# Ternary feed-forward weights made in the projection stage, with reordered moments and roots in the feed-forward loop

### What is the reference?

```python
def _attn(x, W_Q, W_K, W_V, W_O):         # projections, rotary turn, 16 causal heads
    Q, K, V = proj(W_Q), proj(W_K), proj(W_V)
    ...
    return jnp.einsum('bsd,ed->bse', out, W_O)

def _weight_quant(w):
    scale = 1.0 / jnp.clip(jnp.mean(jnp.abs(w)), 1e-05)
    return jnp.clip(jnp.round(w * scale), -1.0, 1.0) / scale

def _act_quant(x):
    scale = 127.0 / jnp.clip(jnp.max(jnp.abs(x), axis=-1, keepdims=True), 1e-05)
    return jnp.clip(jnp.round(x * scale), -128.0, 127.0) / scale

def _bitlinear(x, w):
    return jnp.einsum('bsi,oi->bso', _act_quant(x), _weight_quant(w))

def _ffn(x, w_gate, w_up, w_down):        # 256 -> 1024 -> 256
    gate = jax.nn.silu(_bitlinear(x, w_gate))
    return _bitlinear(gate * _bitlinear(x, w_up), w_down)

h = h + _attn(_layernorm(h), W_Q, W_K, W_V, W_O)
h = h + _ffn(_layernorm(h), w_gate, w_up, w_down)
```

### What was edited?

- The three feed-forward matrices are loaded, summed, scaled, limited and rounded in `queries_keys_values`: ScalarE sums the magnitudes (after turn 1), scales (after turn 3) and rounds (after turn 5); VectorE inverts the means (after turn 1) and limits (after turn 3); TensorE adds over partitions after turn 1. The results are written to DRAM in BF16 (512 KB each), and read back at the start of `bitlinear_ffn`. The scales stay in SBUF.
- On VectorE, `add_projection(t + 2)` stands ahead of `multiply(t)`.
- The limits to -128 and 127 behind the rounding of activations are gone, in `round_x` and in `multiply`.
- On GpSimd, `root(t + 2)` stands ahead of `finish(t - 1)`.

```diff
-        def all_turns(engine, turn):
+        def all_turns(engine, turn, *extras):
 
             pairs = (PAIRS - 3) // 2
-            with engine.Fori(0, pairs) as i:
+            for k, extra in enumerate(extras):
+                turn(2 * k, 0)
+                turn(2 * k + 1, 1)
+                extra()
+            with engine.Fori(len(extras), pairs) as i:
...
+            gate_up = args["ffn_gu"].rearrange("(c p) n -> p c n", p=P)
+            for k in range(2):
+                sp.dma_start(wf[:, k, :].rearrange("p (c n) -> p c n", c=2),
+                             gate_up[:, :, k * 1024:(k + 1) * 1024]).then_inc(part_in[k], 16)
+            sp.dma_start(wf[:, 2, :].rearrange("p (c n) -> p c n", c=8),
+                         args["ffn_down"].rearrange("(c p) n -> p c n", p=P)).then_inc(part_in[2], 16)
+            for k in range(3):
+                sp.wait_ge(part_rounded, k + 1)
+                sp.dma_start(ternary[:, k, :], wq[:, k, :]).then_inc(ternary_out, 16)
...
+            def add_sums():
+                pe.wait_ge(summed, 3)
+                nc.tensor.matmul(ps_total[:, :], ones[:, :], sums[:, :], start=True, stop=True).then_inc(total_done, 1)
+
             turn_x(0)
-            all_turns(pe, turn)
+            all_turns(pe, turn, add_sums)
...
+            def sum_parts():
+                for k in range(3):
+                    act.wait_ge(part_in[k], 16)
+                    last = nc.scalar.activation(wq[:, k, :], wf[:, k, :], ACT.Abs, accum_out=sums[:, k:k + 1])
+                last.then_inc(summed, 3)
+
+            def scale_parts():
+                act.wait_ge(wscale_done, 1)
+                act.wait_ge(consts, 5)
+                for k in range(3):
+                    nc.scalar.activation(wf[:, k, :], wf[:, k, :], ACT.Identity, bias=magic[:, :],
+                                         scale=wscale[:, k:k + 1]).then_inc(part_scaled, 1)
+
+            def round_parts():
+                for k in range(3):
+                    act.wait_ge(part_clipped, k + 1)
+                    nc.scalar.activation(wq[:, k, :], wf[:, k, :], ACT.Copy, bias=-MAGIC).then_inc(part_rounded, 1)
+
             copy_x(0, 0)
-            all_turns(act, turn)
+            all_turns(act, turn, sum_parts, scale_parts, round_parts)
...
+            def invert_total():
+                go = scale_steps.then_wait
+                dve.wait_ge(total_done, 1)
+                go(nc.vector.tensor_scalar(winv[:, :], ps_total[:, :], 1.0 / (1024 * D), 1e-5, ALU.mult, ALU.max))
+                go(nc.vector.reciprocal(wscale[:, :], winv[:, :]))
+                nc.vector.reciprocal(winv[:, :], wscale[:, :]).then_inc(wscale_done, 1)
+
+            def clip_parts():
+                for k in range(3):
+                    dve.wait_ge(part_scaled, k + 1)
+                    nc.vector.tensor_scalar(wf[:, k, :], wf[:, k, :], MAGIC - 1, MAGIC + 1, ALU.max, ALU.min)\
+                        .then_inc(part_clipped, 1)
+
+            scale_steps = Steps(dve, m.sem("dve_scale"), 2)
             for k in range(2):
                 moments(k)
                 normalise(k)
             moments(2)
-            all_turns(dve, turn)
+            all_turns(dve, turn, invert_total, clip_parts)
...
-            gate_up = args["ffn_gu"].rearrange("(c p) n -> p c n", p=P)
+            sp.dma_start(wo[:, :, :], args["att_wo"].rearrange("(c p) n -> p c n", p=P)).then_inc(w_in, 16)
             for k in range(2):
-                sp.dma_start(wf[:, :, k * F:(k + 1) * F], gate_up[:, :, k * F:(k + 1) * F]).then_inc(part_in[k], 16)
-            sp.dma_start(wdf[:, :, :], args["ffn_down"].rearrange("(c p) n -> p c n", p=P)).then_inc(part_in[2], 16)
-            sp.dma_start(wo[:, :, :], args["att_wo"].rearrange("(c p) n -> p c n", p=P)).then_inc(w_in, 16)
+                sp.dma_start(wq[:, k, :, :], ternary[:, k, :].rearrange("p (c n) -> p c n", c=2)).then_inc(up_in, 16)
+            sp.dma_start(wdq[:, :, :], ternary[:, 2, :].rearrange("p (c n) -> p c n", c=FC)).then_inc(down_in, 16)
...
                 if exists(t + 3):
                     take(t + 3, 1 - b)
+                if exists(t + 2):
+                    root(t + 2)
                 if exists(t - 1):
                     finish(t - 1, 1 - b)
-                if exists(t + 2):
-                    root(t + 2)
...
-            pe.wait_ge(consts, 4)
-            pe.wait_ge(sums_done, 1)
-            nc.tensor.matmul(ps_total, ones[:, :], sums[:, :], start=True, stop=True).then_inc(total_done, 1)
-            pe.wait_ge(wq_done, 3)
...
+            pe.wait_ge(up_in, 32)
+            pe.wait_ge(down_in, 16)
             up(0, 0)
...
-            parts = [wf[:, :, 0:F], wf[:, :, F:2 * F], wdf[:, :, :]]
-            rounded = [wq[:, :, 0:F], wq[:, :, F:2 * F], wdq[:, :, :]]
-            for k in range(3):
-                act.wait_ge(part_rounded, k + 1)
-                nc.scalar.activation(rounded[k], parts[k], ACT.Copy, bias=-MAGIC).then_inc(wq_done, 1)
...
-            setup = Steps(dve, m.sem("dve_setup"), 100)
-            go = setup.then_wait
-
-            parts = [wf[:, :, 0:F], wf[:, :, F:2 * F], wdf[:, :, :]]
-            for k, part in enumerate(parts):
-                dve.wait_ge(part_in[k], 16)
-                last = v.tensor_reduce(sums[:, k:k + 1], part, axis=AX.XY, op=ALU.add, apply_absolute_value=True)
-            last.then_inc(sums_done, 1)
-            dve.wait_ge(w_in, 16)
-            dve.wait_ge(total_done, 1)
-            go(v.tensor_scalar(winv[:, :], ps_total, 1.0 / (F * D), 1e-5, ALU.mult, ALU.max))
-            go(v.reciprocal(wscale[:, :], winv[:, :]))
-            go(v.reciprocal(winv[:, :], wscale[:, :]))
-            for k, part in enumerate(parts):
-                go(v.tensor_scalar(part, part, wscale[:, k:k + 1], MAGIC, ALU.mult, ALU.add))
-                v.tensor_scalar(part, part, MAGIC - 1, MAGIC + 1, ALU.max, ALU.min).then_inc(part_rounded, 1)
-
             add_steps = Steps(dve, m.sem("dve_add"), 2)
-            round_steps = Steps(dve, m.sem("dve_round"), 6)
-            z_steps = Steps(dve, m.sem("dve_z"), 5)
+            round_steps = Steps(dve, m.sem("dve_round"), 5)
+            z_steps = Steps(dve, m.sem("dve_z"), 4)
 
             def add_projection(t):
                 add_steps.round(t)
@@ -2285,9 +2317,8 @@
                 go(v.tensor_reduce(amax[:, :], xn[:, :], axis=AX.X, op=ALU.max, apply_absolute_value=True))
                 go(v.tensor_scalar(amax[:, :], amax[:, :], 1e-5, 1.0 / 127.0, ALU.max, ALU.mult))
                 go(v.reciprocal(ascale[:, :], amax[:, :]))
+                v.tensor_scalar(scales[b][:, :], winv[:, 0:2], amax[:, :], None, ALU.mult)
                 go(v.tensor_scalar(xr[:, :], xn[:, :], ascale[:, :], MAGIC, ALU.mult, ALU.add))
-                v.tensor_scalar(scales[b][:, :], winv[:, 0:2], amax[:, :], None, ALU.mult)
-                go(v.tensor_scalar(xr[:, :], xr[:, :], MAGIC - 128, MAGIC + 127, ALU.max, ALU.min))
                 if not isinstance(t, int) or t > 0:
                     dve.wait_ge(xqT_done, t)
                 v.tensor_scalar(xq[:, :], xr[:, :], MAGIC, None, ALU.subtract).then_inc(xq_done, 1)
@@ -2307,17 +2338,15 @@
                 go(v.reciprocal(zscale[:, :], zmax[:, :]))
                 go(v.tensor_scalar(zmul[:, :], zscale[:, :], up_scale[b], 127.0, ALU.mult, ALU.mult))
                 v.tensor_scalar(down_scale[b][:, :], zmax[:, :], winv[:, 2:3], 1.0 / 127.0, ALU.mult, ALU.mult)
-                go(v.tensor_scalar(z[b][:, :], z[b][:, :], zmul[:, :], MAGIC, ALU.mult, ALU.add))
-                v.tensor_scalar(z[b][:, :], z[b][:, :], MAGIC - 128, MAGIC + 127, ALU.max, ALU.min)\
-                    .then_inc(zr_done, 1)
+                v.tensor_scalar(z[b][:, :], z[b][:, :], zmul[:, :], MAGIC, ALU.mult, ALU.add).then_inc(zr_done, 1)
 
             def turn(t, b):
                 if exists(t + 1):
                     round_x(t + 1, 1 - b)
+                if exists(t + 2):
+                    add_projection(t + 2)
                 if exists(t):
                     multiply(t, b)
-                if exists(t + 2):
-                    add_projection(t + 2)
 
```

More of the change, by code:

```diff
@@ L1375, in _, with queries_keys_values @@
                 add_routed(token_tile)
-def queries_keys_values(nc, H, qkv, class_keys, vcls, args):
+def queries_keys_values(nc, H, qkv, class_keys, vcls, winv, ternary, args):
     G = AH // 2
@@ L1399, in queries_keys_values @@
         kpad = m.sb("kpad", [P, AH, 64])
+        wf = m.sb("wf", [P, 3, 2048])
+        wq = m.sb("wq", [P, 3, 2048], BF16)
+        ones = m.sb("ones", [P, P])
+        magic = m.sb("magic", [P, 1])
+        sums = m.sb("sums", [P, 3])
+        wscale = m.sb("wscale", [P, 3])
         ps_xT = m.ps("ps_xT", [P, 2, 2 * P])
@@ L1403, in queries_keys_values @@
         ps_v = [m.ps(f"ps_v{b}", [P, 2, D]) for b in range(2)]
+        ps_total = m.ps("ps_total", [P, 3])
```

(44 more changed lines are left out.)

### What does the profiler show before the change?

The page is one execution under the profiler, slowest core; times in us unless marked ns, Lnnn a source line. Parts: engine busy times, 40 slices in busy tenths (PEclk is TensorE's granted clock), DMA queues, the critical chain, the costliest instruction groups (busy, mean ns, idle before and its releaser), DMA issues. The chain is left out here.

```text
span 2882.2 us, 38792 instructions
## 1 busy us (share of the span) xinstructions
PE 2415.4 (84%) x12021; PEld 1902.1 (66%) x12038; DVE 1827.1 (63%) x3782; ACT 993.0 (34%) x2544; POOL 886.2 (31%) x1440
## 2 busy tenths in 40 slices
PE   7967888856789999999999998688999999846665
PEld 4645767745678888888888887566666666623333
DVE  5847999955445555555555557774566565568887
ACT  1213333322223333333232232114555555434444
POOL 2548888832700000000000017354333333112121
PEclk9988999975999999999999999897989899968887
DMA  2121000010242333234454423000000000010000
GB/s 59 59 90 82 0 0 0 1 39 11 103 176 101 122 131 109 107 129 179 182 182 175 180 75 101 14 2 3 5 4 4 4 4 4 5 51 15 13 15 13
DMA packets 60008, 183.42 MB, mean 64 GB/s; under 512 B 8782, under 2 KB 47247, under 8 KB 53408
## 3 DMA queue, kind: packets, MB, share of 16 engines
q1 hardware_dynamic: 42784, 155.18, 14.9%
q0 software_dynamic: 6272, 16.85, 1.8%
q10 hardware_dynamic: 10880, 10.49, 1.0%
HBM read 148.85 MB, written 33.64 MB: 63 GB/s over the span
## 5 line engine op out<-in xcount | busy, mean ns | idle before, releaser
L1235 PE MATMUL ex_ps_up<-ex_xT,ex_wt 128*128 128x256 f32 x2560 | 573.0, 380 | 15.2 <-DMA ex_b<-experts_b_dram 15.2
L1235 PEld LDWEIGHTS ex_ps_up<-ex_xT,ex_wt 128*128 128x128 f32 x2560 | 481.4, 190 | 87.2 <-issue 21.7
L1207 POOL DMA_INDIRECT ex_routed<-ys_dram,place x66 | 66.5, 1008 | 939.4 <-DMA ys_dram<-ex_yrow 919.6
L1323 DVE SCALAR_TENSOR_TENSOR ex_gl<-ex_ps_up,ex_wt,ex_x 128x256 f32<-128x256 f32 x320 | 140.1, 479 | 265.6 <-ACT ex_x L1276 265.6
L1235 PE MATMUL ex_ps_up<-ex_xT,shared_w 128*128 128x256 f32 x1088 | 245.4, 382 | 4.1 <-DVE ex_glc L1327 3.4
L1276 ACT ACTIVATE ex_x<-ex_ps_up,ex_wt 128x256 f32<-128x256 f32 x320 | 134.4, 471 | 277.3 <-PE ex_ps_up L1235 277.3
L1235 PEld LDWEIGHTS ex_ps_up<-ex_xT,shared_w 128*128 128x128 f32 x1088 | 207.3, 192 | 33.5 <-issue 4.5
L1281 ACT ACTIVATE ex_th<-ex_glc 128x256 f32<-128x256 f32 x228 | 95.0, 417 | 360.6 <-DVE ex_glc L1327 360.6
L1729 POOL CAST at_pad<-qkv 128x64 fp32r (+1 forms) x512 | 99.7, 240 | 324.1 <-PE at_ps_n L1768 324.1
L527 POOL TENSOR_TENSOR rec_nrm<-rec_ss,rec_half 128x65 f32<-128x65 f32 x16 | 172.6, 10785 | 16.5 <-DVE rec_ss L717 16.5
L587 PE MATMUL rec_ps_sk<-rec_T,rec_ident 128*128 128x264 f32 (+1 forms) x480 | 131.0, 434 | 52.4 <-DVE rec_T L733 52.2
(11 more groups left out here) (287 smaller groups left out, 4921.3 us busy)
## 6 DMA issues: line engine op xcount, KB each, us to landing
ex_wt<-experts_dram SPq DMA_DIRECT2D x40, 2568.0 KB, 9.1
xs_dram<-rec_zero_rows SPq DMA_DIRECT2D x10, 1024.0 KB, 12.2
ex_xrow<-xs_dram SPq DMA_DIRECT2D x40, 256.0 KB, 3.0
ys_dram<-ex_yrow ACTq DMA_DIRECT2D x40, 256.0 KB, 3.1
ex_b<-experts_b_dram SPq DMA_DIRECT2D x41, 128.0 KB, 3.3
tok_xa<-tok_x_dram SPq DMA_DIRECT2D x16, 260.0 KB
tok_xr<-tok_xr_dram SPq DMA_DIRECT2D x16, 256.0 KB, 2.8
out_dram<-ff_res SPq DMA_DIRECT2D x32, 128.0 KB, 1.7
```

What stands on the lines that cost most here:

```text
L1235: last = nc.tensor.matmul(ps_up[h % 2][:, w, k, :], w13[t.w][:, c, w, k, h * P:(h + 1) * P], xT[t.b][:, c, :], start=c == 0, stop=c == 1)
L1323: last = nc.vector.scalar_tensor_tensor(gl[:, k, :], ps_up[h % 2][:, 0, k, :], b13[t.w][:, h, 0, k:k + 1], x3[:, k, :], ALU.add, ALU.mult)
```

### How long did it take before?

| quantity | value |
|---|---|
| median of three executions | 2880.92 us (2878.51 to 2882.08) |
| profiled execution | 2884.02 us, span 2882.2 us |
| TensorE busy | 2415.4 us, 84% |
| VectorE busy | 1827.1 us, 63% |
| ScalarE busy | 993.0 us, 34% |
| GpSimd busy | 886.2 us, 31% |
| feed-forward stage, first load issued | at 2526.01 us of the span |
| granted TensorE clock, 2572 to 2660 / 2660 to 2760 / 2760 to 2860 us | 0.81 / 0.85 / 0.80 |
| projection stage, start of two turns of ScalarE's value copy | 1848.12 and 1854.25 us |

### What was predicted before the run?

VectorE was taken to set the last stage's pace, with the ring through ScalarE and TensorE as rival bound. Tiles 54 us plus weights 7 us made 61 us, shaded to 57: 2824 us, range 2804 to 2846 us.

### What happened to the run time?

The edit saved 2.7% of the run time.

| kernel | median (us) | range (us) |
|---|---|---|
| before | 2879.73 | 2878.51 to 2882.08 |
| changed | 2802.31 | 2801.35 to 2803.12 |

The ratio is 0.973 (95% interval 0.9713 to 0.9747): 77.4 us less. The changed kernel's profiled execution took 2803.12 us, with a span of 2801.2 us.

A forecast was written before the change was run, and what follows sets the result against it.

The forecast's parts named there:

- what VectorE loses and what it would then need: Last stage, each tile on VectorE: 0.91 and 0.3 us of limits and 1.0 us of waiting go, 9.7 us become 7.4.
- the wait for the root: Last stage: VectorE's wait for GpSimd's root, 28.1 us over 28 tiles or 1.0 us each, was to go.
- the mean of 7.9 us a tile: Last stage: forecast mean time of a tile, 1.7 us less, 32 times, 54 us.
- the ring through ScalarE and TensorE: Last stage, rounding to next rounding: rival bound, 6.7 us at full clock, above 9 us with up matmuls at half clock.
- the setup and its price: Last stage's start: 20 of 25.2 us go, att_wo's 5 us wait stays; projection stage: 13 us come back; net 7 us.
- The shading: Whole kernel: the gain of 61 us was cut to 57, as GpSimd's additions may still stretch VectorE's work.

### Why was the prediction wrong?

**The outcome and its cause.** The kernel became 77.4 us shorter; 57 us were forecast, 2824 us with a range from 2804 us, and 2802.31 us were measured. The direction was right, and the size was too small; the measured time lies 1.7 us below the range. The main cause of the gain is VectorE's turn in the feed-forward loop: 9.46 us a tile became 7.45 us, which gives 64.3 us of the 81.0 us between the two profiled spans. With the two limits put back alone a tile took 8.46 us, with VectorE's old order alone 8.50 us: 1.01 and 1.05 us, 2.06 us together, against the 2.01 us gained.

**Right: what VectorE loses and what it would then need.** The forecast took 2.2 us from each tile (0.91 and 0.3 us for the limits, 1.0 us for the wait for the root) and said that VectorE would be left with 7.4 us. The measured period is 7.45 us. The starting point was read too high, 9.7 us from a count of instructions in a stretch of 100 us, where first and last rounding give 9.46 us; this is why a forecast of 7.4 us could be right with 2.2 us taken away instead of 2.0 us. So the close fit is in part luck. The sum is also rounded in a loose way: 9.66 us before and 7.9 us after make 1.76 us, 56 us in 32 tiles and not 54; from the measured 9.46 us they would make 50 us.

**Wrong: the mean of 7.9 us a tile.** The forecast then put the loop at 7.9 us, not 7.4, because the ring through ScalarE and TensorE (rounding, transposing, down, up, gate and rounding again) was thought to take over in tiles with slow matmuls. So the tiles were forecast to give 54 us, and they gave 66.5 us. This is the step that failed, for two reasons, the first shown, the second in part.

First, slow tiles do not set the pace one by one. In the changed kernel two of ScalarE's roundings stand 8.94 us apart around up matmuls that took 3.50 us instead of 1.89, and the next ones 6.69 and 6.94 us. VectorE's roundings around the same matmuls stand 7.35 us apart (first two rows; the next two gaps are 7.83 and 7.40 us). The wait table of the changed loop (total us, times, longest) shows what the slow tiles cost VectorE:

```profile
2616.24 0.29 DVE L2324 TENSOR_SCALAR ff_xq<-ff_xr 128x256 bf16<-128x256 f32 x1
...
2623.59 0.29 DVE L2324 TENSOR_SCALAR ff_xq<-ff_xr 128x256 bf16<-128x256 f32 x1
...
POOL ff_rstd L2157 <- DVE ff_mv L2308: 109.8, 31, 6.0
...
DVE H L2306 <- PE ff_ps_h L2190: 2.6, 3, 1.3
...
DVE ff_xn L2314 <- POOL ff_rstd L2158: 0.9, 1, 0.9
```

VectorE waits for TensorE three times in 2545 to 2780 us, 2.6 us in all, and once for the root. Over the whole loop, 11 of ScalarE's 32 gaps are 8.1 us or longer, and only 3 of VectorE's are. So the work that lies ready between the engines covers one slow tile, and the ring makes it good in the next ones. What counts is the ring's mean against VectorE's mean. An estimate from these gaps: had those 11 gaps counted at their own length and all others at VectorE's usual 7.35 us, the mean would be 7.8 us, near the forecast's 7.9 us; it was 7.45 us. With VectorE made lighter by some 1.5 us a tile, the period fell to 6.67 us only, with 10.5 us of waits for TensorE in 26 tiles: at that run's granted clock of 0.98 the ring's mean is about 6.7 us. In the changed kernel, at 0.93, the slow gaps make the ring slower than that, and its own mean there was not measured alone.

Second, the forecast kept the granted clock of before. It rose as the loop became shorter, in the same part of the last stage, 2560 to 2740 us:

| kernel | us a tile | TensorE matmuls in 180 us | granted clock |
|---|---|---|---|
| before | 9.46 | 548 | 0.82 |
| with the two limits put back | 8.46 | 611 | 0.85 |
| with VectorE's old order | 8.50 | 612 | 0.87 |
| with GpSimd's old order | 7.98 | 674 | 0.91 |
| with the weights made in the last stage again | 7.49 | 700 | 0.91 |
| changed | 7.45 | 720 | 0.93 |
| with less work on VectorE | 6.67 | 785 | 0.98 |

The two levels are 1.2 and 2.4 GHz, so 0.82 means that TensorE stood at the lower one for about a third of the time, and 0.93 for about a seventh. The Trainium skill, "TensorE: Matmul & The Clock Gate", section "What's actually happening", says that the clock is held down by default and that activity releases it; these traces agree, with 0.82 in the longest and 0.98 in the shortest loop. What the changed loop would take with the clock held at 0.82 was not tried; so how the missed 12.5 us divide between the two reasons stays open, and 7.9 us might have been nearer at that clock.

**Right: the setup and its price.** Setup was forecast 20 us shorter and was 22.0 us shorter (25.2 to 3.2 us); `att_wo` was first applied 3.2 us after its load was issued, not 5. The projection stage was forecast 13 us longer and was 13.5 us longer: 118.6 to 132.1 us, where TensorE waits 6.36 us for the sums (7 forecast), 3.81 us behind VectorE's limits (4 forecast) and 1.04 us behind ScalarE's last rounding (1 to 2 forecast). These waits are 11.2 us; behind each of the first two, the next eight matmuls of queries and keys took 3.62 us instead of 1.89, which the forecast did not have. Part of the delay was made good behind it, in turns of 5.6 us where they had been 6.1 to 6.3 us. With the weights made in the last stage again, the projection stage took 118.4 us and the kernel 2815.93 us, 13.6 us more than the changed one.

**Not in the forecast: attention.** Of the 13.6 us that moving the weights is worth, 2.8 us are in attention: from its first matmul to the next stage's first load it took 581.9 us before and 579.1 us after the change, with unchanged code. It is there in all five kernels with the moved weights (579.1 to 579.4 us) and in neither of the two without (581.9 and 581.8 us). TensorE is busy for 524.4 to 524.6 us of it in the five, at a granted clock of 0.89, and for 530.0 us in the two, at 0.88. So the difference goes with TensorE's clock; why the clock differs was not found.

**Not in the forecast: GpSimd's order counts in every tile.** The forecast named it beside VectorE's order, with one price for both. With GpSimd's old order alone put back, a tile took 7.98 us, 0.53 us more, and VectorE waited 16.9 us for roots in 27 tiles; with VectorE's old order alone it waited 26.9 us in 27 tiles, as long as before the change. The residual addition waits for a result of ScalarE that comes late in the turn, and a root behind it comes late as well.

**The shading.** 4 us were taken off the sum of 61 us for fear that GpSimd's additions would stretch VectorE's work. The stretch did come (last section): from before to after, the mean of VectorE's normalisation rose from 436 to 511 ns and that of its scaling of the gated row from 745 to 798 ns, 0.13 us a tile or 4.1 us in 32 tiles. But the larger limit, taken at 0.91 us, took only 0.80 us when it was put back. The period of 7.45 us has both in it.

**Drift.** The stages ahead of the projection took 3.2 us less in the changed kernel's profiled execution; over the profiled executions of all seven kernels the first transpose of the projection stage began between 1821.3 and 1828.5 us. No cause in the change is claimed for it. Between the forecast's unshaded 61 us and the 81.0 us between the two spans, the 20 us are 12.5 us in the tiles, 1.5 us in setup less its price, 2.8 us in attention and these 3.2 us. So the drift alone is more than the 1.7 us by which the range was missed, but the tiles are most of the error.

### What carries over to other kernels?

Where one engine sets a loop's pace and a ring of others comes close, compare the two means over many tiles; do not take the worse of both tile by tile, since work that lies ready between the engines lets a slow tile be made good. A cheap result that another engine waits for (a root of one column) should stand ahead of anything in its engine's program that waits for a late result, and its input should be produced one long operation ahead of its use: here the two orders took 1.05 us a tile off together. With VectorE's order alone half of it is lost (0.53 us), and with GpSimd's alone all of it. Read a period from the first and last start of one instruction, not from a count in a short stretch.

### What did the runs show of the hardware?

VectorE's normalisation of 128x256 took 0.41 us in one tile and 0.82 us in another of the changed kernel, the longer one while GpSimd added the residual:

```profile
2614.44 0.41 DVE L2314 TENSOR_SCALAR ff_xn<-H,ff_mv,ff_rstd 128x256 f32 x1
...
2628.59 1.29 POOL L2165 TENSOR_TENSOR ff_res<-ff_res,H 128x256 f32<-128x256 f32 x1 [2.57 <-ACT ff_res L2274]
...
2629.21 0.82 DVE L2314 TENSOR_SCALAR ff_xn<-H,ff_mv,ff_rstd 128x256 f32 x1
...
2635.49 0.72 POOL L2165 TENSOR_TENSOR ff_res<-ff_res,H 128x256 f32<-128x256 f32 x1 [1.71 <-ACT ff_res L2274]
```

GpSimd's addition took 1.29 us there and 0.72 us in the next tile, where it was over before the next normalisation began. So in these rows both pay when they meet, though spans on GpSimd are rough in a profile. The Trainium skill, "GPSIMD Engine Reference", section "1. Specifications", lists the SBUF interfaces as shared with VectorE, with contention for some forms of VectorE's instructions; the rows agree that the two slow each other, and none shows which form this instruction had. The order of work moves this cost about: with VectorE's old order alone the normalisation's mean was 742 ns, in the changed kernel 511 ns.

The second thing is that TensorE's busy time in 2560 to 2740 us rose by 7% only, from 111.51 us before to 118.84 us after the change, while its matmuls went from 548 to 720, 31% more. The first row is the kernel before, the second the changed one:

```profile
2560.00:2740.00 180.00, 111.51 (x548) 61.64 (x556) 150.14 (x377) 75.78 (x112) 36.15 (x74) 0.82 0.04 13
...
2560.00:2740.00 180.00, 118.84 (x720) 71.48 (x718) 164.87 (x430) 99.12 (x144) 48.06 (x96) 0.93 0.05 18
```

A matmul took less time in the mean at the higher clock, so the busy share alone would not have told that TensorE could do nearly a third more.
